# New order of the steps in the software pipeline of an edge-softmax loop

### What is the reference?

```python
w_m = (efeat @ W_msg + b_msg).reshape(E, in_f, -1)      # messages, 16 x 16 for each edge
w_a = (efeat @ W_attn + b_attn).reshape(E, in_f, -1)    # logits
h_src = feat[src][:, :, None]
e1, e2 = w_m * h_src, w_a * h_src
seg_max = jax.ops.segment_max(e2, dst, num_segments=N)
ex = jnp.exp(e2 - seg_max[dst])
denom = jax.ops.segment_sum(ex, dst, num_segments=N)
ft = jax.ops.segment_sum(e1 * ex / denom[dst], dst, num_segments=N)
return ft.sum(axis=1)
```

### What was edited?

The lists of TensorE, ScalarE and VectorE are put in another order. VectorE's `sum_step` 4 moves from the end of one round to the second place of the next, where it works on block b3, and its last drain has one round more. TensorE puts `put_back` 3 and `less_maxima` 3 at the end of the round, one round earlier than before, spreads the two second-half projections apart, and takes `add_products` 6 ahead of 5. ScalarE takes `exp_half` 0 and `by_source` 5 in the block's own round and `by_source` 6 in the next, so the signal that all three are done moves from 5 to 6. The two PSUM banks of the running sums alternate by edge alone, and no longer by block and edge; `diagonals` loses a wait for the sums of two blocks before. The steps themselves compute the same.

```diff
--- before.py
+++ after.py
@@ -537,8 +537,8 @@
         s_rows_c = [r[0:E, :].rearrange("(p t) c -> p t c", p=CH) for r in s_rows]
         m_rows_c = m_rows.rearrange("(p t) c -> p t c", p=CH)
 
-        def sum_ps(b, q):
-            return PS[0:CH, 6 + (ON_PE * b.k + q - FIRST) % 2, :]
+        def sum_ps(q):
+            return PS[0:CH, 6 + (q - FIRST) % 2, :]
 
         def summed(b):
 
@@ -682,7 +682,7 @@
                 PE.wait_ge(l_p, b.count(2, 2))
                 if due(n := b.count(ON_PE, q - FIRST - 1)):
                     PE.wait_ge(l_sp, n)
-                PE.matmul(sum_ps(b, q), ident[:, :], PX[b.k][:, :, q, :], start=True, stop=False)
+                PE.matmul(sum_ps(q), ident[:, :], PX[b.k][:, :, q, :], start=True, stop=False)
 
             def add_sums(b, q):
                 PE.wait_ge(l_dg, b.count(1, 1))
@@ -690,41 +690,41 @@
                     PE.wait_ge(l_s, b.count(FIRST, FIRST))
                 else:
                     PE.wait_ge(l_sp, b.count(ON_PE, q - FIRST))
-                PE.matmul(sum_ps(b, q), chained[b.k % 2][q - FIRST][:, :], ST[b.k % 2][:, :, q - 1, :],
+                PE.matmul(sum_ps(q), chained[b.k % 2][q - FIRST][:, :], ST[b.k % 2][:, :, q - 1, :],
                           start=False, stop=True).then_inc(l_ps, 1)
 
             def steps(b, b1, b2, b3):
-                if b3:
-                    add_products(b3, 6)
                 if b:
                     weigh_logits(b, 0)
-                if b1:
-                    put_back(b1, 3)
-                    put_back(b1, 2)
                 if b3:
                     add_sums(b3, 5)
                 if b1:
-                    less_maxima(b1, 3)
+                    put_back(b1, 2)
                     less_maxima(b1, 2)
+                if b:
+                    weigh_logits(b, 1)
                 if b3:
                     add_sums(b3, 6)
+                if b2:
+                    weigh_messages(b2, 1)
+                if b3:
                     add_products(b3, 7)
                 if b1:
                     put_back(b1, 1)
                 if b3:
                     add_sums(b3, 7)
-                if b:
-                    weigh_logits(b, 1)
-                if b2:
-                    weigh_messages(b2, 1)
                 if b1:
                     less_maxima(b1, 1)
                     put_back(b1, 0)
                     less_maxima(b1, 0)
                 if b2:
+                    add_products(b2, 6)
                     add_products(b2, 5)
                 if b1:
                     weigh_messages(b1, 0)
+                if b:
+                    put_back(b, 3)
+                    less_maxima(b, 3)
 
             def body(b):
                 steps(b, b.before(1), b.before(2), b.before(3))
@@ -744,8 +744,6 @@
                 if not ON_PE:
                     return
                 S.wait_ge(l_fl[b.k], b.slot(16, 16))
-                if due(n := b.on(-2).count(ON_PE, ON_PE)):
-                    S.wait_ge(l_ps, n)
                 for q in range(FIRST, TB0):
                     act = S.activation(chained[b.k % 2][q - FIRST][:, :], ident[0:CH, 0:CH], ACT.Copy, scale=flb[b.k][:, q, 1:2])
                 act.then_inc(l_dg, 1)
@@ -766,34 +764,33 @@
                 for i in range(D):
                     act = S.activation(PX[b.k][:, 1, t, D * i:D * i + D], PX[b.k][:, 0, t, D * i:D * i + D], ACT.Copy,
                                        scale=h[b.k][:, t, i:i + 1])
-                if t == 5:
+                if t == 6:
                     act.then_inc(l_x, 1)
 
             def take_sums(b, q):
                 S.wait_ge(l_ps, b.count(ON_PE, q - FIRST + 1))
                 if due(n := (b2 := b.on(-2)).slot(32, 32)):
                     S.wait_ge(l_st[b2.k], n)
-                S.activation(ST[b.k % 2][:, :, q, :], sum_ps(b, q).rearrange("p (a c) -> p a c", a=2), ACT.Copy).then_inc(l_sp, 1)
+                S.activation(ST[b.k % 2][:, :, q, :], sum_ps(q).rearrange("p (a c) -> p a c", a=2), ACT.Copy).then_inc(l_sp, 1)
 
             def steps(b, b1, b2):
                 if b1:
-                    exp_half(b1, 0)
-                    by_source(b1, 5)
-                if b2:
-                    take_sums(b2, 5)
-                if b1:
-                    exp_factor(b1)
+                    by_source(b1, 6)
                 if b:
                     exp_half(b, 1)
                 if b2:
                     take_sums(b2, 6)
                 if b:
                     by_source(b, 7)
-                    diagonals(b)
                 if b2:
                     take_sums(b2, 7)
                 if b:
-                    by_source(b, 6)
+                    diagonals(b)
+                    exp_half(b, 0)
+                    by_source(b, 5)
+                    exp_factor(b)
+                if b1:
+                    take_sums(b1, 5)
 
             def body(b):
                 steps(b, b.before(1), b.before(2))
@@ -887,70 +884,71 @@
                     V.scalar_tensor_tensor(out=s[:, :, q, :], in0=s[:, :, q - 1, :], scalar=flb[b.k][:, q, 1:2],
                                            in1=P[:, :, q, :], op0=ALU.mult, op1=ALU.add).then_inc(l_s, 1)
 
-            def steps(b, b1, b2):
-                if b:
-                    logits(b, 0)
+            def steps(b, b1, b2, b3):
                 if b1:
                     backward(b1, 2)
+                if b3:
+                    sum_step(b3, 4)
                 if b2:
                     exp_by_source(b2)
                 if b:
-                    forward(b, 0)
-                if b1:
-                    backward(b1, 3)
-                    backward(b1, 4)
+                    logits(b, 0)
                 if b2:
                     messages(b2, 0)
                 if b:
+                    forward(b, 0)
+                    logits(b, 1)
+                if b1:
+                    backward(b1, 3)
+                if b:
                     forward(b, 1)
+                if b2:
+                    messages(b2, 1)
+                if b:
+                    forward(b, 2)
+                if b1:
+                    backward(b1, 4)
+                if b:
+                    forward(b, 3)
                 if b1:
                     backward(b1, 5)
                 if b:
-                    forward(b, 2)
+                    forward(b, 4)
                 if b1:
                     backward(b1, 6)
                 if b:
-                    forward(b, 3)
-                    logits(b, 1)
-                if b2:
-                    messages(b2, 1)
+                    forward(b, 5)
                 if b1:
                     factor(b1)
+                if b:
+                    forward(b, 6)
                 if b2:
                     carried(b2)
                 if b:
-                    forward(b, 4)
+                    forward(b, 7)
                 if b2:
                     sum_step(b2, 0)
                 if b:
-                    forward(b, 5)
+                    backward(b, 0)
                 if b2:
                     sum_step(b2, 1)
                 if b:
-                    forward(b, 6)
+                    backward(b, 1)
                 if b2:
                     sum_step(b2, 2)
-                if b:
-                    forward(b, 7)
-                if b2:
                     sum_step(b2, 3)
-                if b:
-                    backward(b, 0)
-                if b2:
-                    sum_step(b2, 4)
-                if b:
-                    backward(b, 1)
 
             def body(b):
-                steps(b, b.before(1), b.before(2))
+                steps(b, b.before(1), b.before(2), b.before(3))
                 if isinstance(b.i, int) and b.i == NB0 // U0 - SEARCH_VECTOR_TAIL and b.k == 0:
                     search_vector()
                 if isinstance(b.i, int) and b.i == NB0 // U0 - 1 and b.k == U0 - 1:
                     count_in_blocks()
 
             def last(b):
-                steps(None, b, b.before(1))
-                steps(None, None, b)
+                steps(None, b, b.before(1), b.before(2))
+                steps(None, None, b, b.before(1))
+                steps(None, None, None, b)
 
             loop(V, body, NB0, TB0, last=last, u=U0, head=2, tail=SEARCH_VECTOR_TAIL)
             search_vector_2()
```

### What does the profiler show before the change?

How to read it: one execution, slowest core, us unless ns; L and a number is a source line. 1 busy time by engine, 2 the same in 40 slices (tenths; PEclk the granted TensorE clock), 3 DMA queues, 4 the chain that set the end, 5 groups by cost and what they waited for, 6 DMA issues and landing times. The chain is left out here.

```text
span 10704.9 us, 171231 instructions
## 1 busy us (share of the span) xinstructions
PE 9543.0 (89%) x43662; PEld 6896.3 (64%) x43662; DVE 8935.2 (83%) x14186; ACT 8083.4 (76%) x14354; POOL 6986.4 (65%) x6233
## 2 busy tenths in 40 slices
PE   6999999999997189979995788888899889988997
PEld 3444444444443077768884677777788768877886
DVE  8999999999998888965554899999588768876886
ACT  4888888888886078858883788887588758867885
POOL 4555555568585467767776777775377667766776
PEclk8999999999998599989997999999799989989998
DMA  3555555555555289969993111111699879978995
GB/s 122 201 201 201 201 200 200 200 201 203 194 203 198 93 284 311 310 218 278 287 286 112 52 46 45 45 45 34 196 338 337 296 231 339 337 253 273 336 338 188
DMA packets 756893, 2256.63 MB, mean 211 GB/s; under 512 B 278665, under 2 KB 426782, under 8 KB 679934
## 3 DMA queue, kind: packets, MB, share of 16 engines
q1 hardware_dynamic: 395150, 984.91, 27.0%
q10 hardware_dynamic: 161280, 1027.68, 26.5%
q0 software_dynamic: 200304, 242.20, 9.7%
HBM read 1321.84 MB, written 932.33 MB: 211 GB/s over the span
## 5 line engine op out<-in xcount | busy, mean ns | idle before, releaser
L632 POOL DMA_INDIRECT h<-in_x,idx x1568 | 1789.2, 1141 | 1358.8 <-DVE PX L857 811.8
L767 ACT ACTIVATE PX<-PX,h 128x16 f32<-128x16 f32 x9408 | 1926.8, 302 | 0.1
L2183 PE MATMUL PS<-mhr,lhs 128*128 128x392 f32 x6272 | 1250.4, 355 | 194.2 <-DVE lhs L2347 194.2
L2150 POOL DMA_INDIRECT myg<-node_table,mix x784 | 1125.5, 1436 | 405.2 <-issue 236.1
L2246 ACT ACTIVATE mhr<-mhb 128x1568 fp32r<-128x1568 bf16 x784 | 1142.0, 1505 | 278.0 <-DVE mhb L2337 248.2
L2183 PEld LDWEIGHTS PS<-mhr,lhs 128*128 128x128 f32 x6272 | 1144.6, 192 | 276.0 <-ACT mhr L2246 216.8
L1662 PEld LDWEIGHTS PS<-every_weight,dstf 128*128 128x128 f32 x8960 | 1214.0, 190 | 118.3 <-issue 17.3
L1662 PE MATMUL PS<-every_weight,dstf 128*128 128x144 f32 (+1 forms) x8960 | 1242.8, 282 | 8.6 <-DVE dstf L1795 8.2
L1636 POOL DMA_INDIRECT c0yg<-node_table,c0ix x672 | 693.3, 1032 | 406.4 <-POOLq L1986 201.8
L1713 ACT ACTIVATE r1hot<-r1hb 128x3584 fp32r<-128x3584 bf16 x224 | 716.3, 3198 | 204.8 <-PE PS L1652 114.5
L1636 POOL DMA_INDIRECT r0yr<-node_table,r0ix x672 | 713.6, 1062 | 236.2 <-issue 161.8
(11 more groups left out here) (441 smaller groups left out, 21935.2 us busy)
## 6 DMA issues: line engine op xcount, KB each, us to landing
softmax_maxima<-M SPq DMA_DIRECT2D x196, 1024.0 KB, 5.4
softmax_denominators<-ST SPq DMA_DIRECT2D x196, 1024.0 KB
softmax_numerators<-ST SPq DMA_DIRECT2D x196, 1024.0 KB
one_hot_rows_of_sources<-r0hb ACTq DMA_DIRECT2D x224, 896.0 KB
r1hb<-one_hot_rows_of_sources ACTq DMA_DIRECT2D x224, 896.0 KB
c0hb<-one_hot_rows_of_sources ACTq DMA_DIRECT2D x224, 896.0 KB
c1hb<-one_hot_rows_of_sources ACTq DMA_DIRECT2D x224, 896.0 KB
c2hb<-one_hot_rows_of_sources ACTq DMA_DIRECT2D x224, 896.0 KB
```

What stands on the lines that cost most here:

```text
L632: PO.indirect_dma_start(h[b.k][:, q, :], None, io["x"], bass.IndirectOffsetOnAxis(ap=idx[b.k][:, q:q + 1], axis=0))\
L767: act = S.activation(PX[b.k][:, 1, t, D * i:D * i + D], PX[b.k][:, 0, t, D * i:D * i + D], ACT.Copy, scale=h[b.k][:, t, i:i + 1])
L2150: PO.indirect_dma_start(yg[b.k][:, q, :], None, table8, bass.IndirectOffsetOnAxis(ap=ix[b.k][:, q:q + 1], axis=0)).then_inc(m_g[b.k], 16)
L2183: mm = PE.matmul(PS[:, 6 + k, 0:A7 // 2], lhs[(G * b.k + q) % 2][:, 2 * two + r, part, :], hr[(2 * G * b.k + j) % 4][:, r, k * A7 // 2:(k ...
```

### How long did it take before?

| | us |
|---|---|
| median of 3 runs (lowest, highest) | 10702.59 (10701.09, 10706.19) |
| profiled execution: its own time / its span | 10706.19 / 10704.9 |
| TensorE (PE) busy, whole span | 9543.0 (89%) |
| VectorE (DVE) busy, whole span | 8935.2 (83%) |
| ScalarE (ACT) busy, whole span | 8083.4 (76%) |
| GpSimd (POOL) busy, whole span | 6986.4 (65%) |

### Did it help?

Run time went up by 0.67%.

| | before | after |
|---|---|---|
| median of 4 runs each, us | 10701.9 | 10774.1 (10771.5 to 10777.4) |
| ratio to before, 95% interval | | 1.0067, 1.0055 to 1.0079 |
| span of the profiled execution, us | 10704.9 | 10776.6 |
| loop: first to last start of the logits' first-half projection (TensorE), us | 90.8 to 3371.3 = 3280.5 | 90.2 to 3438.8 = 3348.6 |
| drain: from there to the last PSUM sum that ScalarE takes, us | to 3428.1 = 56.8 | to 3498.5 = 59.8 |

The account below looks back on a forecast made before the run. TensorE, busy without a gap in the loop, was taken to set the pace. 10702.6 us before, plus 57 for a fourth projection group per block and 3 for the drain, gave about 10762 us, range 10670 to 10800.

Parts of the forecast that it names:

- TensorE sets the pace: In the loop over 196 blocks TensorE is busy all of 1000 us, VectorE 974; TensorE's starts follow without a gap.
- The price of a stretch of projections: On TensorE, one entry and exit of a 17-row projection group costs about 0.29 us; four groups instead of three, 57 us.
- the change of the row shape: Extra time on TensorE where 17-row projections meet 128-row matmuls: 0.09 us entering, 0.09 leaving, 0.11 on the next records.
- hidden waits for VectorE: The gaps are waits for VectorE's results, which the new order removes: about 10617 us; faster was given 0.20.
- The drain of the pipeline: After the loop, one more drain step of VectorE adds some 3 us.
- waiting longer than that: Earlier or later places of the other steps leave no engine waiting longer than the 57 us term, by spacings of before.

### Why was the prediction right, and where a step of it missed?

The main cause: TensorE, busy without a gap in this loop, pays a price each time it changes between 17-row and 128-row matmuls. The new order parts two projections that had stood together, and TensorE's round over a block grows from 16.77 to 17.08 us. That is 0.31 us in each of 195 rounds, about 60 of the 72 us.

- **TensorE sets the pace.** This held. The prediction read it from TensorE's 1000 busy us in 1000 and from starts that follow each other at exact steps. After the change TensorE is still busy all the time, and VectorE's share fell from 974 to 964 us. A later edit shows the same from the other side: with SyncE's list changed so that VectorE waited 119 instead of 29 us for transfers, the loop of the changed kernel took 3348.2 us against 3348.6.
- **The price of a stretch of projections.** The prediction put it together from four distances between starts, 0.29 us for an entry and an exit, and said 57 us for 196 blocks. Putting one 128-row matmul between the two projections in the kernel before, and nothing else, lengthened its round to the same 17.08 us and its time by 0.55% (0.39 to 0.72%), some 60 us. So the whole price is 0.31 us; 0.29 was right to the rounding of the rows. With the pair joined again in the changed kernel, its loop was 43.8 us shorter and its time 10730.1 us.
- **What the price belongs to.** The prediction named the change of the row shape, and as the strongest other side hidden waits for VectorE. The hidden waits are ruled out: the split in the kernel before, where VectorE's list was not touched, makes the same gaps, and from 1500 to 2500 us each of the 234 projections of the changed kernel that stand between 128-row matmuls took 1.068 to 1.070 us, which a wait for another engine would not do round for round. With projections over all 128 rows the gaps were gone, at 18.92 us a round, the sum of the plain steps. Those projections no longer share the array either, so whether the price hangs on the number of rows or on the sharing is open. The Trainium skill says in "TensorEngine Tiling (Array Packing)", Key Properties, that changing the tiling mode drains TensorE; the trace agrees that a change costs time, 0.31 us for it and its way back and none where all matmuls use 128 rows, but that the time is a drain no run here shows.
- **The drain of the pipeline.** The prediction gave 3 us for one more drain step of VectorE. From the last start of the logits' first-half projection to the last sum taken from PSUM it took 56.8 us before and 59.8 after, so the size was right. That VectorE's step is the cause is not shown: with the pair split in the kernel before, and VectorE's list as it was, this stretch took 58.6 us.
- **No engine "waiting longer than that".** The prediction said of the other steps that their new places "leave no engine waiting longer than that", by the spacings of before, and put nothing into its sum for the filling of the pipeline. Here it missed. The first ten rounds took 179.2 us instead of 168.2, 7.9 us more than ten times 0.31 us explains. They still took 177.6 us with the pair joined again in the changed kernel, and 168.2 us with the pair split in the kernel before, so this loss belongs to the rest of the new order and not to the pair. How much of it is waiting is open: TensorE now does two matmuls of a block (`put_back` 3 and `less_maxima` 3) a round earlier, and its granted clock in 90 to 180 us, a mean of stretches at 1.2 and at 2.4 GHz behind first waits of 19.6 and 9.5 us, was 0.77 instead of 0.83. The forecast, 10762 us, came out 12 us low, by these 8 us and by the 0.02 us a round that the price was short of 0.31.
- **What lay under TensorE.** The waits inside the loop grew as well. In 200 to 3300 us VectorE waited 11 us for the store of the maxima before and 29 us after. While TensorE is the slowest, that costs nothing. When the fourth stretch of projections was taken away again, the same wait grew to 90 us and the loop stayed 24.3 us longer than that of before, 9.4 of them in the first ten rounds; with both pairs joined, and so only two stretches, the kernel still took 1.0011 times the time before. With the fourth stretch taken away and the store issued ahead of the loads, VectorE waited 120 us for the load of the flags instead, and the loop was 29 us longer again. That these transfers make up the remaining 15 us was not shown, as the edit meant to shorten the wait moved it.

So the change costs about 60 us in TensorE's rounds, 8 in the filling of the pipeline and 3 in its drain, and it leaves VectorE with less room before a transfer, which shows only once TensorE is made faster.

### What carries over to other kernels?

When an engine is busy without a gap, ask of a new order what each neighbour costs the other: read the distance from start to start inside a run of one shape, at its entry and at its exit, and count the runs in a round. Keep matmuls of few rows together, but check what the freed time uncovers: here, with the pair joined again, joining one more pair gave 24 us and not the 60 that TensorE's list promised, as VectorE and its transfers were close behind. To tell a loop from its fill and drain, take a step that has the same place in both orders as the mark.

### What was not expected of the hardware?

Four 17-row matmuls that share the array take 0.97 us with another such group behind them, against 1.73 us over 128 rows, so the packing itself saves 0.76 us; one change of rows and back gives 0.31 of that away, over a third, when a stretch holds only one such group. The step behind the exit is charged, too: the 128-row matmul after a projection takes 0.96 instead of 0.86 us from start to start.
